# Feed-forward flips of an attention and feed-forward layer: SBUF-to-SBUF transposing transfers in place of TensorE

**Trace summary.** How to read it: one execution, slowest core, us unless ns; L and a number is a source line. 1 busy time by engine, 2 the same in 40 slices (tenths; PEclk the granted TensorE clock), 3 DMA queues, 4 the chain that set the end, 5 groups by cost and what they waited for, 6 DMA issues and landing times.

```text
span 4301.6 us, 82106 instructions; the slowest of 8 cores (4293.8 to 4301.7 us)
## 1 busy us (share of the span) xinstructions
PE 4121.5 (96%) x28322; PEld 2056.7 (48%) x28322; DVE 2444.7 (57%) x5877; ACT 2091.2 (49%) x2782; POOL 282.0 (7%) x198
## 2 busy tenths in 40 slices
PE   5999999999997799999999999999999999999998
PEld 2555455455454344444444444444444444444444
DVE  3666666666655455555555555555555555555554
ACT  3777677677665243443434344443443434344343
POOL 2012112122221000000000000000000000000000
PEclk9999999999998899999999999999999999999999
DMA  9444554445421400000000000000000000000000
GB/s 207 154 153 156 160 160 156 159 154 171 156 92 51 137 16 20 18 16 23 16 23 16 16 23 16 23 16 16 22 16 23 16 23 16 16 23 16 23 11 20
DMA packets 117085, 273.74 MB, mean 64 GB/s; under 512 B 10188, under 2 KB 51148, under 8 KB 116688
## 3 DMA queue, kind: packets, MB, share of 16 engines
q1 hardware_dynamic: 108368, 260.10, 18.7%
q0 software_dynamic: 8320, 8.39, 1.4%
HBM read 213.93 MB, written 62.91 MB: 64 GB/s over the span
## 4 chain that ended last, share of the span: by engine, by line
PE 94%; DVE 2%; ACT 2%; issue 1%; POOL 1%; DMA 0%; DVEq 0%; POOLq 0%; ACTq 0%; SPq 0%
PE PA L867 20%; PE W L311 11%; PE PC L838 10%; PE PE L845 10%; PE PF L845 10%; PE PD L838 10%; PE W L339 5%; PE W L327 5%; PE PB L818 3%; PE S L196 2%; PE AV L225 2%; PE W L234 2%; ACT xqT L1000 1%; PE W L273 1%; PE AV L221 1%
## 5 line engine op out<-in xcount | busy, mean ns | idle before, releaser
L867 PE MATMUL PA<-wd_sb,hqT 128*128 128x512 fp8e4 x4096 | 967.8, 379 | 3.0 <-ACT d_sb L1020 1.8
L867 PEld LDWEIGHTS PA<-wd_sb,hqT 128*128 128x128 bf16 x4096 | 379.1, 98 | 366.1 <-issue 3.3
L1041 ACT ACTIVATE hqT<-PB,cm 128x512 bf16<-128x512 f32 x512 | 349.4, 682 | 364.4 <-PE PB L818 361.4
L1029 ACT ACTIVATE gs_sb<-PD,czero,statsC 128x512 bf16<-128x512 f32 x256 | 198.9, 777 | 654.6 <-PE PD L838 650.3
L838 PE MATMUL PC<-wg_sb,xqT 128*128 128x512 fp8e4 x2048 | 485.7, 380 | 2.5 <-ACT xqT L1000 2.5
L845 PE MATMUL PF<-wu_sb,xqT 128*128 128x512 fp8e4 x2048 | 483.9, 379 | 1.7 <-DVE Hb L974 1.7
L845 PE MATMUL PE<-wu_sb,xqT 128*128 128x512 fp8e4 x2048 | 485.2, 380 | 0.0
L838 PE MATMUL PD<-wg_sb,xqT 128*128 128x512 fp8e4 x2048 | 483.9, 379 | 0.0
L1029 ACT ACTIVATE gs_sb<-PC,czero,statsC 128x512 bf16<-128x512 f32 x256 | 198.9, 777 | 579.8 <-PE PC L838 579.7
L974 DVE SCALAR_TENSOR_TENSOR Hb<-gs_sb,statsC,PF 128x512 bf16<-128x512 bf16 x256 | 190.7, 745 | 492.5 <-PE PF L845 492.5
L974 DVE SCALAR_TENSOR_TENSOR Hb<-gs_sb,statsC,PE 128x512 bf16<-128x512 bf16 x256 | 191.3, 747 | 475.6 <-PE PE L845 456.4
(11 more groups left out here) (145 smaller groups left out, 4721.1 us busy)
## 6 DMA issues: line engine op xcount, KB each, us to landing
xt<-x SPq DMA_DIRECT2D x64, 512.0 KB, 7.1
wld<-wg SPq DMA_DIRECT2D x64, 512.0 KB, 4.2
xr<-x SPq DMA_DIRECT2D x64, 512.0 KB, 7.7
wld<-wu SPq DMA_DIRECT2D x64, 512.0 KB, 4.0
wld<-wd SPq DMA_DIRECT2D x64, 512.0 KB, 3.9
y<-out_sb SPq DMA_DIRECT2D x64, 512.0 KB, 2.9
x1t<-x1d SPq DMA_DIRECT2D x64, 256.0 KB, 3.2
x1d<-x1s SPq DMA_DIRECT2D x60, 256.0 KB, 5.4
```

Of the source, the lines that this page charges most:

```text
L867: mm = t_.matmul(ps["PA"][:, 512 * hf:512 * (hf + 1)], h.hqT[c % 4][:, 128 * j:128 * (j + 1)], h.wd_sb[:, H * ic + 512 * hf:H * ic + 512 * ...
L1029: s_.activation(h.gs_sb[b % 2][:], h.gate_ps[b % 2], AF.Silu, scale=h.statsC[t % 4][:, 17:18], bias=h.czero[:]).then_inc(sem["silu"], 1)
L1041: s_.activation(h.hqT[c % 4][:], ps["PB"][:, 512 * (u % 2):512 * (u % 2) + 512], AF.Identity, bias=h.cm1536[:]).then_inc(sem["flip_e"], 1)
```

**Timings so far.**

| what | before |
|---|---|
| median of 3 runs | 4305.03 us (4303.97 to 4541.35) |
| the profiled execution: its time, its span | 4304.18 us, 4301.6 us |
| TensorE busy | 4121.5 us, 96% |
| VectorE busy | 2444.7 us, 57% |
| ScalarE busy | 2091.2 us, 49% |
| chain of waits | TensorE 94%, VectorE 2%, ScalarE 2% |
| feed-forward, 3000 to 3400 us: TensorE, VectorE, ScalarE busy | 393.63, 224.02, 166.79 us |
| the same stretch: granted clock, DMA share | 1.00, 0.06 |

**Reference program.**

```python
def _act_quant(x):        # one scale for each token row
    scale = 127.0 / jnp.clip(jnp.max(jnp.abs(x), axis=-1, keepdims=True), 1e-05)
    return jnp.clip(jnp.round(x * scale), -128.0, 127.0) / scale
def _bitlinear(x, w):     # _weight_quant: ternary weights with one scale
    return jnp.einsum('bsi,oi->bso', _act_quant(x), _weight_quant(w))
def _L0_ffn_ref(x, w_gate, w_up, w_down):
    gate = jax.nn.silu(_bitlinear(x, w_gate))
    up = _bitlinear(x, w_up)
    return _bitlinear(gate * up, w_down)
# x: 32 x 2048 x 1024, float32; inner width 4096
x = x + _layernorm(_L0_attn_ref(_layernorm(x), Wq, Wk, Wv, Wo))   # window of 256, token 0 global
x = x + _layernorm(_L0_ffn_ref(_layernorm(x), w_gate, w_up, w_down))
```

**Patch.** The flips of `xqT` and `hqT` leave TensorE and ScalarE. VectorE takes 1536 off the rounded rows and writes them as bf16 (`xq`, `hq`), and SyncE queues a transposing transfer from SBUF to SBUF for each 128x1024 of them: one for a tile's input, four for its hidden rows. `hqT` holds whole tiles, two of them; `uh` holds two quarters. SyncE's order of output stores and row loads changes with it.

```diff
@@ tensor_b: flip(), flip_x() and their calls are gone
-            if icb == 0:
-                t_.wait_ge(sem["flip_e"], use["x", t, 1] + 1)
+            if icb == 0:
+                fl, val = dma_slot("xqT", t + 1, 2)
+                t_.wait_ge(sem[fl], val)
...
-            t_.wait_ge(sem["flip_e"], use["h", c] + 1)
+            if ck % 2 == 0:
+                fl, val = dma_slot("hqT", 4 * ct + ck // 2 + 1, 8)
+                t_.wait_ge(sem[fl], val)
...
-                        h.hqT[c % 4][:, 128 * j:128 * (j + 1)],
+                        h.hqT[ct % 2][:, 128 * ic:128 * (ic + 1)],
@@ vector_b, end of quant(t)
-            v.tensor_scalar(h.uact[t % 2][:, c], h.x1t[t % 6][:, c], q[:, 13:14],
-                            q[:, 14:15], ALU.mult, ALU.add).then_inc(sem["uact"], 1)
+            then(v.tensor_scalar(h.uact[:, c], h.x1t[t % 6][:, c], q[:, 13:14], q[:, 14:15],
+                                 ALU.mult, ALU.add))
+        if t >= 2:
+            fl, val = dma_slot("xqT", t - 1, 2)
+            v.wait_ge(sem[fl], val)
+        v.tensor_scalar(h.xq[t % 2][:], h.uact[:], -MAGIC, None,
+                        ALU.add).then_inc(sem["xq"], 1)
+
+    def whole_h(t, part):
+        c = slice(1024 * part, 1024 * (part + 1))
+        v.wait_ge(sem["uh"], 4 * t + part + 1)
+        if t >= 2:
+            fl, val = dma_slot("hqT", 4 * (t - 2) + part + 1, 8)
+            v.wait_ge(sem[fl], val)
+        v.tensor_scalar(h.hq[t % 2][:, c], h.uh[part % 2][:], -MAGIC, None,
+                        ALU.add).then_inc(sem["hq"], 1)
@@ vector_b, after the row maximum of each block
+            if icb < 2 and t > 0:
+                whole_h(t - 1, 2 * icb)
+                whole_h(t - 1, 2 * icb + 1)
@@ scalar_b: the evictions of PB are gone
-        s_.activation(h.uh[t % 2][:, c], h.Hb[t % 2][:, c], AF.Identity,
+        if 4 * t + part >= 2:
+            s_.wait_ge(sem["hq"], 4 * t + part - 1)
+        s_.activation(h.uh[part % 2][:], h.Hb[t % 2][:, c], AF.Identity,
@@ sync_b
+    def flip_x(t):
+        q.wait_ge(sem["xq"], t + 1)
+        if t >= 2:
+            q.wait_ge(sem["up_f"], ICB * (t - 1))
+        fl, _ = dma_slot("xqT", t + 1, 2)
+        q.dma_start(out=h.xqT[t % 2].rearrange("p (kc t) -> p kc t", t=128),
+                    in_=h.xq[t % 2][:], transpose=True).then_inc(sem[fl], 16)
+
+    def flip_h(t, part):
+        q.wait_ge(sem["hq"], 4 * t + part + 1)
+        if t >= 2:
+            q.wait_ge(sem["down_f"], t - 1)
+        fl, _ = dma_slot("hqT", 4 * t + part + 1, 8)
+        c = slice(1024 * part, 1024 * (part + 1))
+        q.dma_start(out=h.hqT[t % 2][:, c].rearrange("p (kc t) -> p kc t", t=128),
+                    in_=h.hq[t % 2][:, c], transpose=True).then_inc(sem[fl], 16)
...
-    for to in range(NTILE):
-        if to + 5 < NTILE:
-            load_x1(to + 5)
-        q.wait_ge(sem["out"], to + 1)
...
+    for t in range(NTILE + 2):
+        if 0 < t <= NTILE:
+            for part in range(4):
+                flip_h(t - 1, part)
+        if t + 1 < NTILE:
+            flip_x(t + 1)
+        if t >= 2:
+            to = t - 2
+            q.wait_ge(sem["out"], to + 1)
+            so, _ = dma_slot("outst", to + 1, 2)
+            q.dma_start(out=h.yflat[128 * to:128 * (to + 1), :],
+                        in_=h.out_sb[to % 2][:]).then_inc(sem[so], 16)
+            if to + 5 < NTILE:
+                load_x1(to + 5)
```

More of the change, by code:

```diff
@@ L721, in gpsimd_a @@
             ).then_inc(sem[ld + str(hf)], 16)
-    for buf, val in ((h.Ib, 1.0), (h.I16, 1.0)):
+    for buf, val in ((h.Ib, 1.0),):
         done(g.memset(buf[:], val))
@@ L727, in gpsimd_a @@
     for buf, val in ((h.onesf32, 1.0), (h.onesb, 1.0), (h.b1536, MAGIC), (h.cm12, EXPOFF),
-                     (h.cm1536, -MAGIC), (h.c_eps, EPS), (h.czero, 0.0), (h.cmagic, -MAGIC23),
+                     (h.c_eps, EPS), (h.czero, 0.0), (h.cmagic, -MAGIC23),
                      (h.K0bd, 0.0), (h.Q0bd, 0.0), (h.Vt, 1.0), (h.row0, 0.0),
@@ L776 @@
 NBLK = NTILE * ICB
-LAG_T = 9
 LAG_D = 10
[L782 to L791, removed]
 def attention_done(e, h):
@@ L809, in tensor_b @@
     sem, ps = h.sem, h.psum
-    use = flip_order()
     attention_done(t_, h)
[L813 to L827, removed]
     for b in range(NBLK + LAG_D):
@@ L848, in tensor_b @@
             mm.then_inc(sem["up_f"], 1)
[L849 to L855, removed]
         if b >= LAG_D:
@@ L986, in vector_b @@
         scales_h(t)
+    for part in range(4):
+        whole_h(NTILE - 1, part)
     out_norm(NTILE - 2)
@@ L1007, in round_h @@
         c = slice(1024 * part, 1024 * (part + 1))
-        s_.activation(h.uh[t % 2][:, c], h.Hb[t % 2][:, c], AF.Identity,
+        if 4 * t + part >= 2:
+            s_.wait_ge(sem["hq"], 4 * t + part - 1)
+        s_.activation(h.uh[part % 2][:], h.Hb[t % 2][:, c], AF.Identity,
                       scale=h.statsC[t % 4][:, 19:20],
                       bias=h.b1536[:]).then_inc(sem["uh"], 1)
-    evict_x(0)
     for b in range(NBLK + LAG_D + 1):
@@ L1025, in scalar_b @@
             if icb == 0:
-                s_.wait_ge(sem["uact"], 2 * (t + 1))
+                s_.wait_ge(sem["xq"], t + 1)
             if b >= 2:
@@ L1034, in scalar_b @@
             round_h(t - 1, 2 * icb + 1)
[L1035 to L1042, removed]
 def sync_b(q, h):
@@ L1065, in sync_b @@
             load_x1(1)
+            flip_x(0)
     for ck in range(ICB):
@@ L1072, in sync_b @@
         load_x1(t)
-    for to in range(NTILE):
-        if to + 5 < NTILE:
-            load_x1(to + 5)
-        q.wait_ge(sem["out"], to + 1)
-        so, _ = dma_slot("outst", to + 1, 2)
-        q.dma_start(out=h.yflat[128 * to:128 * (to + 1), :],
-                    in_=h.out_sb[to % 2][:]).then_inc(sem[so], 16)
+    for t in range(NTILE + 2):
+        if 0 < t <= NTILE:
+            for part in range(4):
+                flip_h(t - 1, part)
[9 more added lines that the diff above has]
+                load_x1(to + 5)
     for slot in range(2):
@@ L1086 @@
          "var2", "rstd2", "y", "x1", "xr0ld", "abs", "sabs", "wscale", "rounded", "tern",
-         "flip_f", "flip_e", "gate_f", "silu", "up_f", "hprod", "hmax", "hscale", "uh",
-         "uact", "down_f", "down_e", "out"]
+         "gate_f", "silu", "up_f", "hprod", "hmax", "hscale", "uh",
+         "xq", "hq", "down_f", "down_e", "out"]
         + [n + str(i) for n, k in (("empty", NW), ("wkld", 2), ("wvld", 2), ("wqld", 2),
@@ L1091 @@
                                    ("x1st", 2), ("wtst", 2), ("x1ld", 6), ("wguld", 8),
-                                   ("wdld", 8), ("outst", 2))
+                                   ("wdld", 8), ("outst", 2),
+                                   ("xqT", 2), ("hqT", 8))
            for i in range(k)])
@@ L1120, in build @@
         h.Ib = sb("Ib", [128, 128], BF16)
-        h.I16 = sb("I16", [128, 128], FP16)
         h.onesf32 = sb("onesf32", [128, 128], F32)
@@ L1125, in build @@
         h.cm12 = sb("cm12", [128, 1], F32)
-        h.cm1536 = sb("cm1536", [128, 1], F32)
         h.cmagic = sb("cmagic", [128, 1], F32)
@@ L1214, in build @@
             h.x1t = [sc(f"x1t{i}", [128, 1024], BF16) for i in range(6)]
-            h.uact = [sc(f"uact{i}", [128, 1024], FP16) for i in range(2)]
-            h.uh = [sc(f"uh{i}", [128, INNER], FP16) for i in range(2)]
-            h.hqT = [sc(f"hqT{i}", [128, 512], BF16) for i in range(4)]
+            h.uact = sc("uact", [128, 1024], FP16)
+            h.xq = [sc(f"xq{i}", [128, 1024], BF16) for i in range(2)]
+            h.uh = [sc(f"uh{i}", [128, 1024], FP16) for i in range(2)]
+            h.hq = [sc(f"hq{i}", [128, INNER], BF16) for i in range(2)]
+            h.hqT = [sc(f"hqT{i}", [128, INNER], BF16) for i in range(2)]
             h.gs_sb = [sc(f"gs_sb{i}", [128, 512], BF16) for i in range(2)]
```

**Effect.** New time over old: 0.9622, so faster.

| what | before | after |
|---|---|---|
| lowest run | 4299.88 us | 4129.54 us |
| the profiled execution | 4304.18 us | 4129.54 us |
| die medians of that execution's spans | 4299.6 and 4296.6 us | 4124.4 and 4124.4 us |
| ratio of the comparison, 95% interval | | 0.9622 [0.9588, 0.9657] |
| 3000 to 3400 us: TensorE, VectorE, ScalarE busy | 393.63, 224.02, 166.79 us | 400.00, 255.81, 117.01 us |

The kernel became 3.8% faster, about 174 us by the spans of the profiled executions. The plain median of the five runs, 4210.55 us, is higher because in three of them one die ran at a lower granted clock; the comparison leaves these out.

A forecast was written before the change was run, and what follows sets the result against it. The prediction took TensorE to bound the feed-forward stage. From 4305 us it took 197 us for flips leaving TensorE's row and added 10 us for the first and last tiles: about 4117 us, range 4095 to 4270 us.

The forecast's parts named there:

- A tile loses 3.1 us, 197 us in all: Feed-forward stage, TensorE's row: without x flips (1.32 us) and eight hidden flips (0.22 us each), 64 tiles save 197 us.
- ScalarE's relief is off the path: Feed-forward stage: ScalarE loses ten evictions a tile, which was not to shorten the kernel.
- VectorE's extra passes are off the path: Feed-forward stage: VectorE gains five passes of 0.55 us, 2.75 us a tile, while little more than half busy.
- About 8 us for a transfer, two to six microseconds needed: First hidden quarter, before the down-projection: about 8 us available; a transposing transfer estimated at two to six.
- The strongest way to a slower kernel: Five serial transfers a tile, 10 us or more each, replace TensorE as bound: about 4660 us; slower by over 2%: 0.23.
- The first tile and the last pay some 10 us: Both ends of the feed-forward stage: nothing hides these tiles' flips, which costs some 10 us in all.

**Why the prediction was right.**

The forecast was 4117 us, in a range of 4095 to 4270, with 0.70 for faster by over 2%; the kernel took 4129.54 us in its profiled run, a ratio of 0.9622 [0.9588, 0.9657]. The mechanism was right; one term of the sum, the price of the stage's two ends, was too small by more than half.

**Main cause.** TensorE's row sets the feed-forward stage, and the flips stood in that row. Taking them out cut a tile from 44.54 to 41.44 us, which is 192 matmuls of 0.216 us back to back; from the first to the last down-projection matmul the stage shrank from 2813.4 to 2620.7 us, 192.7 us. Two runs split this. With the 40 flip matmuls of a tile put back on TensorE, waiting for nothing and read by nobody, the changed kernel took 4266.73 us, 137 us more: that is the price of the flips' own columns in the row. In the kernel before, with its two x flips set one block apart, the die medians fell by 54.3 us: the wait of a hidden flip for a PSUM half that ScalarE had yet to empty. 137 + 54.3 = 191.3 us, nearly the whole 192.7. The two were measured in different kernels, so that the sum comes out is a check; each part has its own timeline, 0.23 us for every four flips and no wait between spread flips.

**"A tile loses 3.1 us, 197 us in all": right in size, too coarse in cause.** It counted 1.32 us for the x flips with their wait. The runs show 0.45 us for the eight matmuls and 0.87 us for the order of the kernel before, in which a flip of hidden rows stood right behind both x flips and waited for the PSUM half of the first. With x flipped on TensorE and only the hidden rows by transfer, the kernel took 4136.82 us, almost as fast as with both moved: the transfers of x save 27.6 us in the steady stage and cost 19.9 at its start.

**ScalarE's relief is off the path: right, but for one wait.** With its evictions gone and only the flip matmuls back, the kernel gave up 137 us of its gain, so ScalarE's freedom had bought none of these. Its one link to TensorE's row in the steady stage was the x eviction that a hidden flip waited for, and spreading the two x flips took that away with all evictions still on ScalarE.

**VectorE's extra passes are off the path: right, and dearer in the forecast than on the chip.** They were put at 0.55 us each from the row of another pass; alone, one takes 0.43. VectorE rose from 224 to 256 us of 400, or from 24.9 to 26.5 us a tile, and TensorE never waited for it there.

**"About 8 us for a transfer, two to six microseconds needed": right.** In the steady stage the slack measured 7.7 us and a transposing transfer lands in 3.2. At the kernel's end four of them took SyncE's queue 5.42 us, 1.36 each, so five a tile take some 7 of 41.4 us. The strongest way to a slower kernel, transfers of 10 us or more that set the tile, was nowhere near. "DMA: Bandwidth & Descriptors" of the Trainium skill, section Latency and other measured facts, has 261 GB/s for a transposing transfer whose middle dimension is not contiguous and about 350 to 400 GB/s for the contiguous case. Here the queue's pace, 262,144 bytes in 1.36 us, is 193 GB/s, below both.

**"The first tile and the last pay some 10 us": the term that was mis-sized.** With 197 us forecast for the row and 174 gained, the two ends cost about 23 us in place of 10, and these 13 us are what lies between the forecast of 4117 and the measured 4129.54 us. The forecast looked for the latency of unhidden transfers. At the start, from the first gate to the first down matmul, the eight cores lost 19.3 us on average: SyncE issues its transfers in order, and the second tile's stood behind eight loads of down weights and three of rows, was queued 20.7 us after its data were ready and took 7.5 us to land, so that TensorE idled 16.25 us and then ran its next matmuls at half pace. With that one transfer queued ahead of the down weights the kernel took 4115.87 us, 12.8 us less by the die medians; a wait of 5.13 us then appeared at the first hidden quarter, which was queued 2.2 us late and took 7.6 us to land while those weights were in flight. At the end the last tile's down-projection came after 3.66 us of idle time, until ScalarE had evicted the tile before, with its first matmuls at half pace: the time from the last up-projection to the last down matmul went from 26.8 to 27.2 us though its ten flips, 2.2 us, were gone.

**What to carry to other kernels.**

Where one engine's row is full, price a removal by start-to-start times and split what it holds into work and waits: here 0.87 of the 1.32 us were an order of buffers that a two-block spread removed without any transfer. When work moves to a DMA queue, steady-state slack isn't enough; read the queue's order at the start of the stage, where it also carries the bulk loads. If the sum is near the line, count the link behind the one that you mend as well: mending one wait of 16 us here uncovered another of 5, only part of which was the queue's order: a transfer that lands in 3.2 us in the steady stage took 7 to 8 while bulk loads were in flight. And compare the same stretch over all cores before a difference of a few microseconds is put down to the change; the slowest cores of two executions need not be the same one.

**What the runs showed of the hardware.**

- A transposing transfer costs the DMA engines more than a plain one for its bytes. In the steady stage the share of busy time rose from 0.06 at 19 GB/s to 0.23 at 51 GB/s: 0.17 for 32 GB/s more, 0.0053 per GB/s against 0.0032 for the plain traffic. From this an estimate of one transfer's time on the engines is 0.17 x 41.44 / 5 = 1.4 us, close to the 1.36 us that it takes the queue when four follow one another. Packets under 512 B went from 10,188 to 348,108. Nothing waited for it there, and no matmul got longer.
- TensorE fell to its lower level after some short idle stretches and not after others. Behind 16.25 us of idle time, and behind 5.13 us in the run with the earlier transfer, eight matmuls of 512 columns took 3.36 us in place of 1.73 and the next eight 2.50; behind 2.48 us in that run they took 3.31. Behind 1.88 us at 1459.74 us, in the changed kernel, eight kept 1.72. The length of the stretch alone doesn't tell: at the changed kernel's end all eight cores idled 3.7 us, and the 64 matmuls behind it took 16.92 us on the slowest core and 13.97 on core 1.
- With bulk weight loads in flight, transposing transfers took 7.5 us to land (the second tile's input), and 7.1 and 7.6 us in the run with the earlier transfer (that input and the first hidden quarter), against 3.2 in the steady stage.
